# Attention: the masks of heads 1 to 3 of a PSUM set are issued ahead of the wait for the set's first bank, head 0 last

## The diff under test

`add_mask` takes a list of heads. Masks of heads 1, 2 and 3 now come ahead of the wait for the set's first bank, and the mask of head 0, whose bank is the first one, behind it. The waits move from the body into `row_scores` and `scores`. The scores themselves go in the order 1, 2, 3, 0. No matmul is added or dropped.

```diff
--- before.py
+++ after.py
@@ -916,6 +916,7 @@
     in_set = [0, 0, 0, 1] if with_max else [0, 1, 0, 1]
     max_in_set = [0, 1, 1, 1]
     TURN = (1, 2)
+    FIRST, OTHERS = 0, (1, 2, 3)
     ex = [net.big[:, 4 * n:4 * n + 4, :] for n in range(2)]
     outT = net.tmps
 
@@ -940,19 +941,22 @@
                 for sem, count in ready[name]:
                     pe.wait_ge(sem, count)
 
-            def add_mask(base, mask):
+            def add_mask(base, mask, heads):
                 n = mask.shape[1]
-                for j in range(HG):
+                for j in heads:
                     at = PS[:, base + j, 0:2 * wide].rearrange("p (a c) -> p a c", a=2)[:, :, 0:n]
                     pe.matmul(at, net.ident_bf[:], bc(mask.unsqueeze(1), [P, 2, n]), start=True, stop=False, skip_group_check=True)
 
             def row_scores(g):
 
                 base = 4 * max_in_set[g]
-                add_mask(base, mask_qk)
+                add_mask(base, mask_qk, OTHERS)
+                if g >= 2:
+                    pe.wait_ge(max_added, g)
+                add_mask(base, mask_qk, (FIRST,))
                 blocks = ((0, WINDOW, 0, P), (P, wide, P - WINDOW, wide)) if local else ((0, 0, 0, P), (P, P, 0, wide))
                 for q0, c, k0, n in blocks:
-                    for j in range(HG):
+                    for j in (*OTHERS, FIRST):
                         ins = pe.matmul(PS[:, base + j, c:c + n], queries(g, j, q0, P), keys(g, j, k0, n), start=False, stop=True,
                                         skip_group_check=True)
                 ins.then_inc(row_scores_ready, 1)
@@ -966,9 +970,15 @@
             def scores(g):
 
                 base = 4 * in_set[g]
-                add_mask(base, mask_kq)
+                add_mask(base, mask_kq, OTHERS)
+                if with_max:
+                    pe.wait_ge(max_added, g + 1)
+                before = [n for n in range(g) if in_set[n] == in_set[g]]
+                if before:
+                    pe.wait_ge(out_read, before[-1] + 1)
+                add_mask(base, mask_kq, (FIRST,))
                 for k0, c, n in ((0, 0, wide), (P, wide, P)):
-                    for j in range(HG):
+                    for j in (*OTHERS, FIRST):
                         ins = pe.matmul(PS[:, base + j, c:c + n], keys(g, j, k0, P), queries(g, j, k0, n), start=False, stop=True,
                                         skip_group_check=True)
                 ins.then_inc(scores_ready, 1)
@@ -995,22 +1005,16 @@
                 when("all")
                 row_scores(1)
                 turn_max(0)
-                pe.wait_ge(max_added, 1)
                 scores(0)
                 turn_max(1)
-                pe.wait_ge(max_added, 2)
                 row_scores(2)
                 outputs(0)
-                pe.wait_ge(out_read, 1)
                 scores(1)
                 turn_max(2)
-                pe.wait_ge(max_added, 3)
                 row_scores(3)
                 outputs(1)
-                pe.wait_ge(out_read, 2)
                 scores(2)
                 turn_max(3)
-                pe.wait_ge(max_added, 4)
                 scores(3)
                 outputs(2)
             else:
```

## The computation

```python
def sdpa(q, k, v, mask):
    scores = jnp.einsum('bhqd,bhkd->bhqk', q, k) / np.sqrt(HD).astype(np.float32)
    scores = jnp.where(mask, scores, jnp.float32(-1e+30))
    probs = jax.nn.softmax(scores, axis=-1)
    return jnp.einsum('bhqk,bhkd->bhqd', probs, v)
...
i = jnp.arange(x.shape[1])
diff = i[:, None] - i[None, :]
mask = (diff >= 0) & (diff < WIN)      # local; the global one is i[:, None] >= i[None, :]
```

## Baseline

| what | value |
|---|---|
| time, median of 3 runs (lowest to highest) | 401.94 us (401.73 to 403.37) |
| the profiled execution's own time | 401.99 us |
| its span on the slowest core (all cores) | 400.2 us (393.6 to 400.2) |
| PE busy | 297.7 us, 74% |
| PE weight loads busy | 202.4 us, 51% |
| DVE busy | 193.9 us, 48% |
| ACT busy | 162.7 us, 41% |
| mask matmuls of the attention (L947) | 128, 21.2 us busy, 11.4 us of idle time just before them |
| mean granted TensorE clock, slowest core | 0.895 |

### Its profile

The page is one execution under the profiler, slowest core; times in us unless marked ns, Lnnn a source line. Parts: engine busy times, 40 slices in busy tenths (PEclk is TensorE's granted clock), DMA queues, the critical chain, the costliest instruction groups (busy, mean ns, idle before and its releaser), DMA issues. The chain is left out here.

```text
span 400.2 us, 7405 instructions; the slowest of 8 cores (393.6 to 400.2 us)
## 1 busy us (share of the span) xinstructions
PE 297.7 (74%) x2957; PEld 202.4 (51%) x2957; DVE 193.9 (48%) x583; ACT 162.7 (41%) x297; POOL 19.1 (5%) x35
## 2 busy tenths in 40 slices
PE   0349967875868786998878785777859799766793
PEld 0137753543626454896644373443326577553561
DVE  1436984324244535212363535734664696854333
ACT  3245433444524236653324553332335673333124
POOL 2000210000000003000000000000002000400100
PEclk9988986799998999999699999997868899987558
DMA  8999990000000000000000000000000000000000
GB/s 197 307 344 323 340 324 8 2 2 0 2 0 2 0 2 2 0 2 0 0 2 2 0 2 1 2 2 0 1 0 3 2 2 2 3 4 1 2 0 13
DMA packets 2162, 19.00 MB, mean 47 GB/s; under 512 B 208, under 2 KB 848, under 8 KB 1232
## 3 DMA queue, kind: packets, MB, share of 16 engines
q1 hardware_dynamic: 2128, 18.53, 14.5%
HBM read 18.40 MB, written 0.13 MB: 46 GB/s over the span
## 5 line engine op out<-in xcount | busy, mean ns | idle before, releaser
L262 PE MATMUL PS<-masks 128*128 128x512 bf16 x137 | 42.6, 440 | 11.0 <-PEq L102 8.9
L131 ACT ACT_TABLE_LOAD x29 | 37.2, 1283 | 20.1 <-PEq L102 19.4
L1047 ACT ACTIVATE big<-PS 128x1536 f32<-128x1536 f32 (+1 forms) x20 | 26.4, 1323 | 39.2 <-PE PS L972 39.2
L410 PE MATMUL PS<-w_l_mixer,R 128*128 128x128 f32 x26 | 8.0, 375 | 30.0 <-DVE R L379 18.9
L947 PE MATMUL PS<-masks 128*128 128x256 bf16 (+1 forms) x128 | 21.2, 289 | 11.4 <-DVE qk L1061 6.2
L262 PEld LDWEIGHTS PS<-masks 128*128 128x128 bf16 x137 | 14.0, 110 | 28.3 <-issue 18.9
L1057 DVE TENSOR_REDUCE turned<-PS 128x4 f32<-128x512 f32 (+2 forms) x24 | 20.3, 888 | 12.2 <-PE PS L956 12.2
L410 PEld LDWEIGHTS PS<-w_l_mixer,R 128*128 128x128 f32 x26 | 3.9, 156 | 36.8 <-issue 19.1
L947 PEld LDWEIGHTS PS<-masks 128*128 128x128 bf16 x128 | 10.5, 99 | 19.6 <-DVE qk L1061 9.0
L1037 DVE COPY tmps<-PS 128x256 f32<-128x256 f32 x14 | 6.0, 425 | 29.2 <-PE PS L982 29.2
L1233 ACT ACTIVATE big<-PS,w_l_attend 128x256 f32<-128x256 f32 x32 | 13.6, 477 | 10.5 <-PE PS L1201 10.5
(11 more groups left out here) (340 smaller groups left out, 587.7 us busy)
## 6 DMA issues: line engine op xcount, KB each, us to landing
w_l_up<-in_l_up SPq DMA_DIRECT2D x2, 2048.0 KB, 32.8
w_l_down<-in_l_down SPq DMA_DIRECT2D x2, 2048.0 KB, 39.3
w_l_experts<-in_l_experts SPq DMA_DIRECT2D x1, 3038.0 KB, 14.9
w_l<-in_l SPq DMA_DIRECT2D x1, 2993.5 KB, 52.6
w_l_attend<-in_l_attend SPq DMA_DIRECT2D x1, 1724.0 KB, 21.9
w_l_mixer<-in_l_mixer SPq DMA_DIRECT2D x1, 864.0 KB, 46.3
w_l_mixer<-in_l_mixer SPq DMA_DIRECT2D x1, 529.0 KB, 17.4
w_l_mixer<-in_l_mixer SPq DMA_DIRECT2D x1, 323.5 KB, 5.7
```

What stands on the lines that cost most here:

```text
L131: act.activation(net.scratch[:, net.tables:net.tables + 1], net.w["eps"][:, 0:1], func)
L262: pe.matmul(self.PS[:, bank, :], self.ident_bf[:], self.masks[:, 0:512].bitcast(BF16), start=True, stop=True)
L410: ins = pe.transpose(PS[:, 0, t * P:(t + 1) * P], (net.R if tok is None else tok)[:, t, :], w["ident"][:])
L1047: act.activation(ex[g % 2][:, :, 0:cols], PS[:, base:base + 4, 0:cols], ACT.Exp, scale=scale).then_inc(exp_ready, 1)
```

## A guess before measuring

TensorE's own order of work was taken to set the pace where the change acts. 14 x 0.33 + 8 x 0.41 = 7.9 us, less at most 0.2 us of losses, came off 401.94 us: 394.3 us, range 392.4 to 396.8 us.

## Timing with the edit

Faster: a run takes 2.6% less time than it did.

The changed kernel took 392.6 us (median of 4 runs, 392.45 to 393.11) against 402.65 us for the kernel before (4 runs, 401.73 to 405.09). The ratio is 0.9743 with a 95% interval of 0.9696 to 0.979, so 8.5 to 12.2 us of 402.65 us are gone. On the 401.94 us that the forecast started from, the ratio gives 391.6 us.

The account below looks back on a forecast made before the run.

Parts of the forecast that it names:

- Faster: Whole kernel: faster by over 0.5%, at a chance of 0.95; 0.04 for within 0.5%, 0.01 for slower.
- the mechanism of the masks: Attention on TensorE: three of four masks move into idle times of 0.52 and 0.51 us, 0.33 or 0.41 us a wait.
- 8.6 us of slower matmuls: Slowest core's TensorE: if denser attention took its granted clock from 0.895 to 0.87, the time would be about 402.6 us.
- That the wait stands on TensorE's path: Before the masks: TensorE idles for VectorE's add or a bank's copy; its order of work sets the pace, 22 waits.
- The sum of 7.9 us: All five attentions: three masks saved per wait, 14 waits of 0.33 us at 256 columns, 8 of 0.41 us at 320.
- "At most 0.2 us" of losses: Attention: spots such as the second turned maximum could keep some of the saving, at most 0.2 us in all.
- The clip at the second turned maximum: Second turned maximum: its reduce ends at 133.34 us, scores at about 133.4 us, so the saving was just enough to fit.

## Review

### Why the prediction was right in kind and too small

**Main cause.** TensorE used to write all four masks of a bank set after a wait of about 0.5 us. Now three of the four run inside that wait, and 22 such waits stood on the path. Where TensorE has its full clock, that shortens the five attention stages by 7.3 of the 10.05 us measured (22.44 to 20.68 us for each of the two in the expert blocks, 21.03 to 18.73 us in layer 2, 11.62 to 10.80 us for the local one of layer 1, and 0.66 us in the global one). With one mask ahead instead of three an expert block's attention took 21.94 us, and with the order of the heads alone 22.44 us, ratio 1.0003 for the kernel. So it is the moved masks, each 0.105 to 0.11 us at 256 columns, and not the order of heads or the split at the wait.

**What was forecast and what came.** Forecast were 394.3 us, 7.6 us less than 401.94 us, with a range of 392.4 to 396.8 us. Measured were 392.6 us against 402.65 us, 10.05 us less; by the ratio of 0.9743 it would be 391.6 us on the old basis, just below the range, and the 7.6 us lie below the interval of 8.5 to 12.2 us. Faster was right, and so was the mechanism of the masks. The size was a quarter too small. The forecast's own sums hold but for small slips: 401.94 - 7.9 + 0.2 is 394.2 us, not 394.3, and 8.6 us of slower matmuls on top of the forecast's 394.3 is 402.9 us, not 402.6.

**That the wait stands on TensorE's path.** Right. After the change the maxima, the exponentials and the copies begin earlier by what TensorE saves; at one place only, the second turned maximum, VectorE became the limit, for 0.06 us.

**The sum of 7.9 us, 14 waits of 0.33 us and 8 of 0.41 us.** Right within 8% for the attention at the full clock. The gross saving was as computed: 0.34 us a wait in the trace, and 0.82 us for the two waits of the local attention. Net it was 7.3 us.

**"At most 0.2 us" of losses.** Too small by 0.4 us. Two things take off 0.6 us. The change makes `scores` wait twice in a row in the attentions with a maximum, and the second wait costs about 0.08 us even where the first is long met: with masks ahead only in layer 2, the untouched attentions of the expert blocks grew from 22.44 to 22.59 us by it. That is 0.15 us in each of three stages. The clip at the second turned maximum, which was expected to be just avoided, did occur: VectorE's maxima end at 131.29 + 1.22 = 132.51 us and the turn starts at 132.56 us, 0.06 us later than it could, in each of two stages.

**What the sum left out: the clock outside the attention, on the slowest core.** This is the step that failed: the saving of the attention was taken off the time of the slowest core as it stands, and a change of that core's clock elsewhere was put at nothing. The clock was named as a danger that would make the time longer, with 402.6 us, and not as something that could also shorten it by a few us. The time is that of the slowest of eight cores. Over 23 runs of the kernel before (median 402.9 us) the slowest core's span was 401.0 us and the median core's 396.8 us; over the 4 of the changed kernel 390.8 and 388.8 us. The median core gained 8.0 us, near the 7.3 us of the attention, and the slowest gained 10.2 us. By the granted clocks of these runs the slowest core spent on average 82.7 us at the half clock before and 71.9 us after, all cores 74.0 and 68.0 us. In the profiled executions the slowest core before had a granted clock of 0.77 and 0.75 in the two stretches behind layer 2's attention (1.0 is 2.4 GHz, 0.5 is 1.2 GHz), and took 42.8 us for them; the slowest core after had 0.81 and 0.93 and took 39.0 us, with VectorE's work unchanged at 24 us. The clock did not help everywhere: in layer 2's attention six of the eight cores of the changed kernel, the slowest among them, had 1.8 to 2.0 us at the half clock and took 19.6 us instead of 18.73 us.

**Is that a lasting part of the change?** Not as a whole. With 0.8 us of extra VectorE work at the end of layer 2's attention and nothing else altered, the changed kernel took 395.3 us, 2.7 us more. In its profiled execution seven of eight cores took 42.0 to 42.3 us for the same two stretches, against 38.7 to 41.0 us without the extra work. 1.9 us of the surplus can thus be lost by a shift of 0.8 us. The Trainium skill, "TensorE: Matmul & The Clock Gate", section "Part 1: The HAM clock gate (the "warmup" mystery)", says that the clock follows how busy the array has been recently and that the point at which it changes varies from run to run. By that rule a shifted start can meet another clock, and the traces agree in so far as the same code took 38.2 to 42.8 us on the eight cores of one execution before. That the shift, and not the idle time that came with it, changed the clock is not shown.

**What stays open.** Every kernel with fewer masks behind waits gained more than its attention stages explain: about 1.4 us with one mask ahead (399.2 us), 1.7 us with layer 2's masks alone (399.3 us). With the masks of the expert blocks alone (396.8 us) the interval is too wide to say. A part of the surplus may therefore go with less waiting in general. The changed kernel with 7.1 us of extra VectorE work at the ends of the five attentions, whose time came back to 402.5 us, would fit that as well: the average core's time at the half clock rose from 68 to 86 us. But with one mask ahead it stayed at 74 us, as before the change, and the time fell by more than the attentions all the same. How the 2.7 us divide between fewer waits and a lucky start was not separated.

### What to carry to other kernels

Where a block of work waits for one buffer of a set, look at which parts of it write to the others: here the parts that could go ahead fitted into a wait of 0.5 us, and their duration times the number of such waits gave the change of the stages at the full clock within 8%. Put only the wait that is still needed in front of what remains, since a second, met wait cost about 0.08 us each time (a kernel without the second wait was not measured). For a kernel whose TensorE is often granted half its clock, and whose time is that of the slowest of eight cores, count the stages and the total apart, and give the total a margin of some 2 to 3 us to both sides.

### What the runs showed of the hardware that had not been expected

- Two waits in a row on TensorE's queue, the first already met: the matmul behind them started 0.15 us after the end of what the second waits for, instead of about 0.06 us. This gave +0.15 us for two such places in a stage of 22.44 us.
- 0.8 us of extra VectorE work in one stage moved the end by 2.7 us (392.6 to 395.3 us). In the two stretches behind layer 2's attention the granted clock was 0.74 and 0.86 on core 1 of the shifted kernel, and 0.81 and 0.93 on the slowest core of the kernel without the shift.
- Matmuls into banks 1 to 3 did not slow a reader of bank 0: ScalarE's copy of the first bank took 0.38 us and VectorE's add 0.42 us with three masks running beside them, as before, when TensorE stood idle beside them.
